# A cross-interaction network on eight cores: dense features padded to 128 rows, two idle matmuls dropped from the tail, and the last contraction copied out in two halves

## The chip, the cores and the metric

The kernel runs on one Trainium2 chip, as one program on all 8 cores. Each core takes 128 of the 1024 samples and shares nothing with the others. The time is device microseconds of the slowest core. Engines are named as the profile names them: PE is TensorE (matmuls), PEld its weight loads, DVE is VectorE, ACT is ScalarE, POOL is GpSimd and SP is SyncE, which here only starts transfers.

## The reference

39 embedding rows of 16 numbers are looked up for each sample. Three cross-interaction layers follow, and a small network on their sums and 16 dense features:

```
def _cin_layer(X0, Xi, W, b):
    Wr = W.reshape(H, F0_, Fi)
    return jnp.einsum('hjk,bjd,bkd->bhd', Wr, X0, Xi) + b[None, :, None]
X0 = e                                   # (1024, 39, 16)
for W, b in Ws:                          # three layers, H = 128
    Xi = _cin_layer(X0, Xi, W, b)
    res.append(Xi.sum(axis=2))
z = jnp.concatenate(res, axis=1)         # (1024, 384)
h = jnp.concatenate([z, dense_ctx], axis=1)          # (1024, 400)
h = jnp.maximum(h @ W_top1 + b_top1, 0.0)            # 512
h = jnp.maximum(h @ W_top2 + b_top2, 0.0)            # 256
y = h @ W_top3                                       # 1
```

## The kernel before

Each engine has one program written out by hand; semaphores alone order them. A core has 128 samples x 16 dimensions = 2048 columns, in `NT` = 16 groups of 128 columns (8 samples each).

**Head.** PE looks the small tables up with one-hot matmuls, GpSimd gathers the large ones, and the first layer's weights are folded. While PE has nothing to do, `warm` (L780) gives it matmuls of a tile of zeros whose result nobody reads.

**Middle.** For each group `g` the second layer (`layer1`, L893, L898, L901) runs 10 banks of 3 matmuls. ACT (L556) and DVE (L747 to L752) scale the banks by the embeddings and sum them, POOL adds up ACT's part. The result is the tile `x2`. In the last group DVE makes it: L760 adds POOL's sum and DVE's own, L763 folds the two halves and raises `x2_made`.

**Third layer.** It is summed over the 16 dimensions, so `contract(g)` (L910) forms for each group the products of `x2` and the embeddings, summed over the dimensions, as one 128x320 matmul into the bank `g_ps`. 320 is `FS` = 40 rows j of 8 samples, the 40th being the plain sum over the dimensions. ACT copies the bank to `g_sb` (`keep_g`, L563) and raises `g_kept`. When all 16 groups are there, 39 matmuls (L1007) contract `g_sb` with the third layer's weights.

**Tail.** PE's order is: `contract(14)`; `h1_first` for blocks 2, 3 and 0 of the first dense layer; 2 idle matmuls; `contract(15)`; `h1_first(1)`; the 39 matmuls L1007; the rest of the network (L1010, L1014, L1020, L1025). `h1_first(m)` is two matmuls: L992 with `z1` (128 rows contracted) and L993 with the dense features, `dense_sb` and `wt1d_sb`, which have 16 rows. Matmuls on 32-bit floats run as two passes, so the trace counts two records for each.

**Transfers.** SP issues the loads of the tail's weights (L394) when the first chunk of layer 1 stands, `wt1d` and `dense` among them, and then the third layer's weights in three pieces (L399), each of which waits for earlier ones in the count `late_loaded`. PE waits for all of them ahead of `h1_first(2)`.

Of the kernel before, what the change touches and what calls it, by code (L numbers as in the profile page):

```python
# [20 lines left out]
B, F, D, H = 1024, 39, 16, 128  # L21
BT = B // CORES
COLS = BT * D
NT = COLS // 128
SB = 128 // D
# [153 lines left out]
FS = F + 1  # L179
M1, M2 = 512, 256  # L180
C1, C2 = M1 // 128, M2 // 128

WARM = (4, 2)

W1_PIECES = ((0, 3), (3, 5), (5, 8), (8, 10))
# [3 lines left out]
def build(nc, a, y_out):  # L190
# [5 lines left out]
    ACT = mybir.ActivationFunctionType  # L196
# [3 lines left out]
    with ctx:  # L200
        def sb(name, shape, dt=fp32):
            return ctx.enter_context(nc.sbuf_tensor(name, shape, dt))

        def pb(name, shape):
            return ctx.enter_context(nc.psum_tensor(name, shape, fp32))

        def sem(name):
            return ctx.enter_context(nc.semaphore(name))
# [31 lines left out]
        w1_lo = sb("w1_lo", [H, F * H], fp32r)  # L240
        w2_sb = sb("w2_sb", [H, F, H])
        wt1_sb = sb("wt1_sb", [128, 3, M1])
        wt1d_sb = sb("wt1d_sb", [D, M1])
        dense_sb = sb("dense_sb", [D, BT])
        wt2_sb = sb("wt2_sb", [128, C1, M2])
        wt3_sb = sb("wt3_sb", [128, C2])
        bias = sb("bias", [128, 5 + C1 + C2])
# [15 lines left out]
        g_sb = sb("g_sb", [H, FS, BT])  # L263
# [16 lines left out]
        g_ps = pb("g_ps", [128, N])  # L280

        z3_ps, mlp_ps = y_ps[:, TURN, :], y_ps[:, TURN + 1, :]
# [72 lines left out]
        g_made = sem("g_made")  # L355
        g_kept = sem("g_kept")
# [114 lines left out]
        def _(act):  # L471
# [89 lines left out]
            def keep_g(g):  # L561
                act.wait_ge(g_made, g + 1)
                nc.scalar.activation(g_sb[:, :, SB * g:SB * (g + 1)], g_ps[:, 0:FS * SB].rearrange("k (j b) -> k j b", b=SB),  # L563
                                     ACT.Copy).then_inc(g_kept, 1)
# [33 lines left out]
                end = nc.scalar.activation(diag[:, (NT - 1) % 2, 0:F, b], x0_t[:, NT - 1, :], ACT.Copy, scale=mask[:, b:b + 1])  # L598
            end.then_inc(last_diag_made, 1)
            keep_g(NT - 2)  # L600
            keep_g(NT - 1)
            act.wait_ge(z3_made, 1)
            nc.scalar.activation(z3[:, :], z3_ps[:, 0:BT], ACT.Identity, bias=bias[:, 3 + C1 + C2:4 + C1 + C2]).then_inc(z3_kept, 1)
            act.wait_ge(h1_made, 1)
# [170 lines left out]
        def _(pe):  # L775
            mm = nc.tensor.matmul
            def warm(n, into=mlp_ps):

                for _ in range(n):
                    mm(into[:, 0:128], h1[:, 0, :], h1[:, 0, :], start=True, stop=True)  # L780

            pe.wait_ge(warm_made, 1)
            warm(WARM[0])

            pe.wait_ge(blocks_made, 2)
# [18 lines left out]
            def look_up(i):  # L805

                y, f0, f1, v = LOOKS[i]
                hots_ready((f1 - 1) // BC)
                for k, (piece, _) in enumerate(PIECES_A):
                    if f0 == piece:  # L810
                        pe.wait_ge(tab_a_loaded[k], 16)
                if f0 == NA:
                    pe.wait_ge(tab_b_loaded, 16)
                bank = x1_ps[:, :] if y == X1_BANK else y_ps[:, y, :]
                for f in range(f0, f1):
                    rows = tab_a[:, f, :] if v == VA else tab_b[:, f - NA, :]
                    end = mm(bank[:, (f - f0) * v * D:(f - f0 + 1) * v * D], one_hot[:, f, :], rows, start=True, stop=True)
                end.then_inc(looked_up, 1)
# [50 lines left out]
            def wait_read(m):  # L869

                g, n = divmod(m, NBANK)
                if n in act_banks(g):
                    pe.wait_ge(bank_scaled, scaled_to(g, n))
                else:
                    pe.wait_ge(stepped, steps_to(g, n))
# [122 lines left out]
            wait_read(ends[TURN + 1])  # L998
            h1_first(0)
            wait_read(ends[TURN])  # L1000
            warm(WARM[1], z3_ps)
            last(*which)
            contract(NT - 1)
            h1_first(1)
            pe.wait_ge(g_kept, NT)
            for j in range(F):
                end = mm(z3_ps[:, 0:BT], w2_sb[:, j, :], g_sb[:, j, :], start=j == 0, stop=j == F - 1)  # L1007
            end.then_inc(z3_made, 1)
            for m in range(C1):
# [86 lines left out]
```

## Time and profile before

| | us |
|---|---|
| median of 3 runs | 210.33 (209.82 to 211.45) |
| the profiled execution | 209.91 |
| its span on the slowest core (core 5) | 208.1 |
| span of the other cores | 205.9 to 207.8 |
| PE busy, core 5 | 196.4 (94% of the span) |
| VectorE, ScalarE, GpSimd busy | 135.9, 111.4, 132.1 |

The median is that of whole executions. The profiled execution is another one, 209.91 us, of which 208.1 us lie between the first and the last instruction of core 5. All times read from the trace are those of core 5 unless another core is named, counted from its span's start.

### The profile page before, as it was taken

Reading aid. Unit: us, or ns where it says so; the run is one execution under the profiler, and the core shown is the slowest. Engines: PE = TensorE matmul, PEld = TensorE weight load, DVE = VectorE, ACT = ScalarE, POOL = GpSimd, SP = SyncE. Lnnn points to the kernel's source line nnn. Section 1 sums busy time; section 2 is a strip of 40 time slices with the busy share of each in tenths; the row PEclk is TensorE's granted clock in tenths of the full one; section 3 lists DMA queues with packets and bytes.
Section 4 is the critical chain, followed back from the end, with each engine's and each line's share of the span. In section 5 each row is a group of like instructions: output and inputs, shape, how many; then the busy total and the mean of one; then the engine's idle time right before and its main releaser. Section 6 shows DMA issues by size and latency. Waiting matters only on the chain.

```text
span 208.1 us, 3112 instructions; the slowest of 8 cores (205.9 to 208.1 us)
## 1 busy us (share of the span) xinstructions
PE 196.4 (94%) x934; PEld 153.6 (74%) x934; DVE 135.9 (65%) x438; ACT 111.4 (54%) x359; POOL 132.1 (63%) x145
## 2 busy tenths in 40 slices
PE   5973999999999999999999999999999999999995
PEld 4853998655777677777777777777776778887993
DVE  2519957764956656767676767877777899775001
ACT  3520836425656566586656667726464575784012
POOL 3747661134859776979887697886847689883000
PEclk9997599999999999999999999999999999999999
DMA  5989400844400000000000000000000000000000
GB/s 114 260 218 300 138 0 2 254 167 170 164 0 0 2 3 2 0 0 0 5 0 0 0 0 2 0 3 0 0 0 0 8 0 0 0 0 0 3 0 0
DMA packets 3414, 9.45 MB, mean 45 GB/s; under 512 B 1099, under 2 KB 1484, under 8 KB 3398
## 3 DMA queue, kind: packets, MB, share of 16 engines
q1 hardware_dynamic: 2774, 8.87, 14.1%
q0 software_dynamic: 480, 0.12, 0.7%
q10 hardware_dynamic: 144, 0.26, 0.4%
q8 instruction: 7, 0.11, 0.2%
q14 instruction: 9, 0.07, 0.1%
HBM read 9.25 MB, written 0.00 MB: 44 GB/s over the span
## 4 chain that ended last, share of the span: by engine, by line
PE 81%; DVE 6%; ACT 4%; another core or an unknown queue 3%; issue 3%; DMA 2%; DVEq 0%
PE y_ps L901 16%; PE y_ps L893 16%; PE y_ps L898 16%; PE x_ps L867 11%; PE g_ps L780 5%; PE y_ps L1007 4%; PE g_ps L910 4%; PE g_ps L849 4%; ACT scaled L556 3%; DVE emb L641 2%; DMA ids_sb<-in_ids 2%; DVE scaled L630 1%; DVE acc L752 1%; DVE products L700 1%
## 5 line engine op out<-in xcount | busy, mean ns | idle before, releaser
L556 ACT ACTIVATE scaled<-y_ps,x_t 128x128 f32<-128x128 f32 x292 | 83.3, 368 | 56.1 <-PE y_ps L901 52.1
L752 DVE SCALAR_TENSOR_TENSOR acc<-y_ps,x_t,acc 128x128 f32<-128x128 f32 x300 | 84.5, 343 | 21.4 <-PE y_ps L901 20.4
L454 POOL TENSOR_TENSOR scaled<-scaled 128x512 f32<-128x512 f32 x57 | 73.3, 1285 | 36.8 <-ACT scaled L556 34.8
L893 PE MATMUL y_ps<-w_hi,x_hi 128*128 128x512 f32 (+1 forms) x160 | 72.8, 455 | 0.4 <-ACT x_hi L546 0.4
L901 PE MATMUL y_ps<-w_hi,x_lo 128*128 128x512 f32 (+1 forms) x160 | 62.6, 391 | 0.1
L898 PE MATMUL y_ps<-w_lo,x_hi 128*128 128x512 f32 (+1 forms) x160 | 62.3, 390 | 0.0
L893 PEld LDWEIGHTS y_ps<-w_hi,x_hi 128*128 128x128 f32 x160 | 30.1, 188 | 12.3 <-issue 3.5
L898 PEld LDWEIGHTS y_ps<-w_lo,x_hi 128*128 128x128 f32 x160 | 30.2, 189 | 10.3 <-issue 4.1
L901 PEld LDWEIGHTS y_ps<-w_hi,x_lo 128*128 128x128 f32 x160 | 30.1, 188 | 7.6 <-DVE x_lo L705 1.3
L867 PE MATMUL x_ps<-products,w_sb 117*128 117x512 f32 (+2 forms) x70 | 29.3, 510 | 0.0
L415 POOL DMA_INDIRECT emb<-in_tbl,ids_sb x15 | 15.0, 997 | 8.9 <-issue 3.5
L700 DVE TENSOR_TENSOR products<-l_left,g_ps 117x512 f32<-117x512 f32 (+2 forms) x28 | 17.3, 619 | 3.4 <-PE g_ps L849 3.4
L849 PE MATMUL g_ps<-xs,sel 78*117 78x512 f32 (+2 forms) x33 | 14.5, 439 | 0.8 <-ACT g_sb L563 0.7
L867 PEld LDWEIGHTS x_ps<-products,w_sb 117*128 117x128 f32 x70 | 12.4, 190 | 3.2
L446 POOL TENSOR_TENSOR diag<-x_t,consts 128x312 f32<-128x312 f32 x15 | 10.9, 725 | 5.1 <-ACT x_t L528 5.1
L747 DVE SCALAR_TENSOR_TENSOR acc<-y_ps,x_t,b_rows 128x128 f32<-128x128 f32 x16 | 5.6, 347 | 12.6 <-PE y_ps L901 12.1
L780 PE MATMUL g_ps<-h 128*128 128x128 f32 x64 | 10.4, 340 | 3.4 <-DVE emb L641 3.4
L780 PEld LDWEIGHTS g_ps<-h 128*128 128x128 f32 x64 | 10.1, 253 | 3.7 <-DVE emb L641 3.7
L458 POOL TENSOR_TENSOR scaled<-scaled 128x256 f32<-128x256 f32 x16 | 11.8, 736 | 1.3
L464 POOL TENSOR_TENSOR scaled<-scaled,acc 128x256 f32<-128x256 f32 x15 | 11.1, 738 | 1.2
L910 PE MATMUL g_ps<-diag,x 128*128 128x320 f32 x32 | 11.2, 432 | 0.0
L849 PEld LDWEIGHTS g_ps<-xs,sel 78*117 78x117 f32 x33 | 5.9, 178 | 5.0 <-ACT g_sb L563 2.4
(108 smaller groups left out, 157.8 us busy)
## 6 DMA issues: line engine op xcount, KB each, us to landing
w_sb<-in_w SPq DMA_DIRECT2D x3, 832.0 KB, 4.5
g_sb<-in_w SPq DMA_DIRECT2D x2, 768.0 KB
wt_sb<-in_wt SPq DMA_DIRECT2D x1, 768.0 KB, 4.9
w_sb<-in_tables SPq DMA_DIRECT2D x1, 640.0 KB
w_sb<-in_tables SPq DMA_DIRECT2D x1, 512.0 KB
g_sb<-in_w SPq DMA_DIRECT2D x1, 512.0 KB
wt_sb<-in_wt SPq DMA_DIRECT2D x1, 512.0 KB, 5.3
g_sb<-in_w SPq DMA_DIRECT2D x1, 448.0 KB
```

The costliest lines, as they stand in the source:

```text
L415: pool.indirect_dma_start(out=emb[:, n, :], out_offset=None, in_=a[f"tbl_{ORDER[n]}"], in_offset=bass.IndirectOffsetOnAxis(ap=ids_sb[:, n: ...
L454: nc.gpsimd.tensor_tensor(total, total, scaled[:, k, n, :], ALU.add).then_inc(pool_step, 1)
L556: end = nc.scalar.activation(scaled[:, g % 2, i, m * H:(m + 1) * H], y_ps[:, (NBANK * g + n) % YRING, m * H:(m + 1) * H], ACT.Copy, scale= ...
L700: nc.vector.tensor_tensor(products[:, t, 0:w], l0_left[:, q % 2, 0:w], spread_bank(q, t)[0:P0, 0:w], ALU.mult).then_inc(products_made, 1)
L752: nc.vector.scalar_tensor_tensor(into, y, x, into, ALU.mult, ALU.add).then_inc(stepped, 1)
L780: mm(into[:, 0:128], h1[:, 0, :], h1[:, 0, :], start=True, stop=True)
L849: mm(spread_bank(q, t)[0:P0, 0:w], sel[:, 1 + t, :], xs[:, at:at + w], start=True, stop=True).then_inc(spread_made, 1)
L867: mm(x1_ps[:, 0:WIDTH[q]], w0_sb[:, t, :], products[:, t, 0:WIDTH[q]], start=t == 0, stop=t == NT0 - 1).then_inc(products_used, 1)
L893: mm(out, hi, w1_hi[:, cols], start=True, stop=False)
L898: mm(out, hi, w1_lo[:, cols], start=False, stop=False)
L901: mm(out, lo, w1_hi[:, cols], start=False, stop=True).then_inc(y_made, 1)
L910: mm(g_ps[:, 0:FS * SB], x2[:, g % 2, :], diag[:, g % 2, :, :].rearrange("c j b -> c (j b)"), start=True, stop=True).then_inc(g_made, 1)
```

## The change

1. `wt1d_sb` and `dense_sb` get 128 rows in place of 16, as do their inputs: 112 rows of zeros are put under them. L993 contracts 128 rows, with the same result.
2. The two idle matmuls ahead of `contract(15)` are gone (`WARM` is now the 4 of the head alone).
3. ACT copies the bank of `contract(15)` in two instructions, rows j 0 to 19 and rows 20 to 39, and each raises `g_kept`. The first of the 39 matmuls waits for the first half, and the 21st (j = 20) for the second.

```
-WARM = (4, 2)
+WARM = 4
@@
-        wt1d_sb = sb("wt1d_sb", [D, M1])
-        dense_sb = sb("dense_sb", [D, BT])
+
+        wt1d_sb = sb("wt1d_sb", [128, M1])
+        dense_sb = sb("dense_sb", [128, BT])
@@
             keep_g(NT - 2)
-            keep_g(NT - 1)
+
+            act.wait_ge(g_made, NT)
+            g_last = g_ps[:, 0:FS * SB].rearrange("k (j b) -> k j b", b=SB)
+            for j0, j1 in ((0, FS // 2), (FS // 2, FS)):
+                nc.scalar.activation(g_sb[:, j0:j1, SB * (NT - 1):], g_last[:, j0:j1, :], ACT.Copy).then_inc(g_kept, 1)
@@
             wait_read(ends[TURN])
-            warm(WARM[1], z3_ps)
             last(*which)
             contract(NT - 1)
             h1_first(1)
             pe.wait_ge(g_kept, NT)
             for j in range(F):
+                if j == FS // 2:
+                    pe.wait_ge(g_kept, NT + 1)
                 end = mm(z3_ps[:, 0:BT], w2_sb[:, j, :], g_sb[:, j, :], start=j == 0, stop=j == F - 1)
@@
-        "wt1d": Wt1[3 * H:],
+        "wt1d": np.concatenate([Wt1[3 * H:], np.zeros((128 - D, M1), Wt1.dtype)], axis=0),
@@
-        own = {"ids": ids[mine], "dense": dense[mine].T}
+        own = {"ids": ids[mine], "dense": np.concatenate([dense[mine].T, np.zeros((128 - D, BT), dense.dtype)], axis=0)}
```

PE in the tail, before, from `contract(14)` to the first of the 39 matmuls. In the names, `x_ps` and `y_ps` are the banks of the dense layer, `z` is `z1` and `h` the tile of zeros; the brackets name semaphores.

```order
L910 MATMUL g_ps<-diag,x 128x320 [waits diag_made,x2_made,g_kept]
L992 MATMUL x_ps<-z,wt_sb 128x128 [waits z1_made,late_loaded]
L993 MATMUL x_ps<-dense_sb,wt1d_sb 128x128
L992 MATMUL x_ps<-z,wt_sb 128x128
L993 MATMUL x_ps<-dense_sb,wt1d_sb 128x128
L992 MATMUL y_ps<-z,wt_sb 128x128 [waits stepped]
L993 MATMUL y_ps<-dense_sb,wt1d_sb 128x128
L780 MATMUL y_ps<-h 128x128 [waits bank_scaled]
L780 MATMUL y_ps<-h 128x128
L910 MATMUL g_ps<-diag,x 128x320 [waits last_diag_made,x2_made,g_kept]
L992 MATMUL y_ps<-z,wt_sb 128x128
L993 MATMUL y_ps<-dense_sb,wt1d_sb 128x128
```

The same place now, from the third `h1_first` on; the changed kernel's line numbers are 5 or 6 higher (L997, L998 for L992, L993; L915 for L910; L1013 for L1007).

```order
L997 MATMUL y_ps<-z,wt_sb 128x128 [waits stepped]
L998 MATMUL y_ps<-dense_sb,wt1d_sb 128x128
L915 MATMUL g_ps<-diag,x 128x320 [waits x2_made,last_diag_made,g_kept,bank_scaled]
L997 MATMUL y_ps<-z,wt_sb 128x128
L998 MATMUL y_ps<-dense_sb,wt1d_sb 128x128
L1013 MATMUL y_ps<-g_sb,w_sb 128x128 [waits g_kept]
L1013 MATMUL y_ps<-g_sb,w_sb 128x128 x19
L1013 MATMUL y_ps<-g_sb,w_sb 128x128 [waits g_kept]
L1013 MATMUL y_ps<-g_sb,w_sb 128x128 x18
```

The idle pair is gone, its wait for `bank_scaled` has passed to `contract(15)`, and the 39 matmuls have a second wait after the 20th.

## Rows read from the trace of the kernel before

**Rows 1.** The page: PE's granted clock in 40 slices of 5.2 us (tenths).

```profile
PEclk9997599999999999999999999999999999999999
```

**Rows 2.** The chain of waits in order of time, the tail: start, length, what.

```profile
187.76 0.54 PE g_ps L910 x2
188.30 0.22 PE x_ps L992 x2
188.52 0.41 PE x_ps L993 x2
188.93 0.42 PE x_ps L992 x2
...
190.60 0.64 PE y_ps L780 x4
...
192.00 0.41 PE y_ps L993 x2
192.41 8.90 PE y_ps L1007 x78
201.32 0.45 PE y_ps L1010 x4
```

**Rows 3.** The timeline, PE's weight loads ahead of the last contraction: start, length.

```profile
190.11 0.29 PEld L993 LDWEIGHTS y_ps<-dense_sb,wt1d_sb 16*128 16x128 f32 x2
190.52 0.52 PEld L780 LDWEIGHTS y_ps<-h 128*128 128x128 f32 x4
190.97 0.30 PEld L910 LDWEIGHTS g_ps<-diag,x 128*128 128x128 f32 x2
```

**Rows 4.** The timeline, DVE and ACT around the last contraction, and PE's start after them.

```profile
190.06 0.29 DVE L763 TENSOR_TENSOR x<-acc 128x128 f32<-128x128 f32 x1
191.81 0.44 ACT L563 ACTIVATE g_sb<-g_ps 128x320 f32<-128x320 f32 x1 [2.77 <-PE g_ps L910]
192.34 0.71 PE L1007 MATMUL y_ps<-g_sb,w_sb 128*128 128x128 f32 x4
205.46 0.35 DVE L772 TENSOR_SCALAR h<-y_ps,bias 128x128 f32<-128x128 f32 x1 [1.71 <-PE y_ps L1020]
205.87 0.09 PEld L1025 LDWEIGHTS y_ps<-h,wt_sb 128*1 128x1 f32 x2 [0.35 <-DVE h L772]
```

**Rows 5.** Groups by shape, ACT's copies out of PSUM (count, busy us, mean ns).

```profile
L528 ACT ACTIVATE x_t<-g_ps 128x156 f32<-128x156 f32 x1 | 0.3, 301 | 0.4 <-PE g_ps L858 0.4
L521 ACT ACTIVATE l_left<-g_ps 117x128 f32<-117x128 f32 x1 | 0.3, 277 | 1.5 <-PE g_ps L849 1.5
```

**Rows 6.** Transfers: issues (KB each, us to landing), and SP's last loads.

```profile
w_sb<-in_w SPq DMA_DIRECT2D x3, 832.0 KB, 4.5
...
wt1d_sb<-in_wt1d SPq DMA_DIRECT2D x1, 32.0 KB, 4.9
...
42.98 9.53 SPq L399 DMA_DIRECT2D w_sb<-in_w  x3
```

**Rows 7.** Stretches, core 1 twice, core 2: busy of each engine, then PE's clock.

```profile
16.00:18.00 2.00, 1.19 (x6) 1.19 (x7) 1.97 (x13) 0.00 (x0) 1.46 (x3) 0.77 0.97 323
...
20.00:22.00 2.00, 1.86 (x14) 1.67 (x13) 1.87 (x4) 1.62 (x4) 1.54 (x2) 0.87 1.00 330
...
16.00:18.00 2.00, 1.34 (x9) 1.34 (x10) 2.00 (x13) 0.00 (x0) 1.67 (x2) 1.00 0.95 293
```

**Rows 8.** The timeline, PE after a gap in the head: cores 5, 1, 2.

```profile
13.89 0.39 PE L817 MATMUL y_ps<-w_sb,scaled 128*128 128x160 f32 x1 [1.14 <-issue]
...
16.82 2.59 PE L780 MATMUL g_ps<-h 128*128 128x128 f32 x11 [2.02 <-DVE emb L641]
...
16.66 2.58 PE L780 MATMUL g_ps<-h 128*128 128x128 f32 x16 [2.03 <-DVE emb L641]
```

**Rows 9.** One run of weight loads on core 5, seen from two starting points.

```profile
20.48 8.15 PEld L780 LDWEIGHTS g_ps<-h 128*128 128x128 f32 x53
...
24.11 4.52 PEld L780 LDWEIGHTS g_ps<-h 128*128 128x128 f32 x36
```

More of the change, by code:

```diff
@@ L782, in _ @@
             pe.wait_ge(warm_made, 1)
-            warm(WARM[0])
+            warm(WARM)
             pe.wait_ge(blocks_made, 2)
```

## The prediction, made before the changed kernel ran

> **What bounds the kernel now.** I read the page first, then the chain of waits, then the timeline of each engine in the last 20 us. The page has PE busy for 94% of the span, at full clock in all slices but two of the head [rows 1]. The chain of waits is PE almost throughout, and in the tail it is PE alone up to the dense layers [rows 2]. So the change must be judged where it lies: between the end of the second layer (187.76 in the chain, where `contract(14)` starts) and the first of the 39 matmuls (192.41), and by what releases each step there. What comes behind, 8.90 us for 78 passes of the 39 matmuls and the dense layers, keeps its instructions; it can only start earlier, unless the clock falls.
>
> **The step time in the tail.** The chain gives the steps, the timeline the records. In the chain a matmul of two passes takes 0.22 us where it follows others of 128 rows: L1010 has 4 passes in 0.45, L1007 78 in 8.90, which is 0.228 for two [rows 2]. L993, and each L992 behind an L993, takes 0.41 to 0.42. So each change between 16 rows and 128, in either direction, costs 0.19 us. The timeline shows where: after an L993 the next load starts only as that matmul's two passes are through, at 190.52 after 190.11, while two loads in a run of 128 rows are not held apart like that [rows 3].
>
> **Part 1, the rows of zeros.** The six matmuls from `h1_first(2)` to `h1_first(0)` take 0.22 + 5 x 0.416 = 2.30 us (188.30 to 190.60, rows 2). At 128 rows they take 0.22 + 5 x 0.228 = 1.36, and end at 189.66 in place of 190.60. The L993 of `h1_first(1)` (192.00, 0.41) saves 0.19 as well. The passes do not get longer for 128 rows: L992 has them and its 0.22 is the run's usual step.
> A rule speaks against this part. The Trainium skill, "TensorE: Matmul & The Clock Gate", section "LDWEIGHTS (loading the stationary operand)", says that a weight load is set by its columns, and that 32 rows take as long as 128; by that alone the padding would save nothing. Here the record of a 16-row load is as long as the others, and yet the step is 0.19 longer. "TensorEngine Tiling (Array Packing)", section "Key Properties", says that changing the tiling mode drains the engine; the trace agrees, if 16 rows count as such a mode, and I go by the rows.
> The transfers grow: `wt1d` from 32 to 256 KB [rows 6] and `dense`, a quarter of its columns, from 8 to 64 KB: 280 KB more ahead of the third layer's weights in SP's queue. A piece of those, 832 KB, lands 4.5 us after its issue [rows 6], 185 KB per us, so they come 1.5 us later. They were issued by 42.98 + 9.53 = 52.5 us, hence are there by 57 now and by 59 then, and PE first asks for them at 188. The 130 us between hide it; without that cover it would be the 1.5 us. I take 0. SP's queue has only the output behind them.
>
> **Part 2, no idle pair.** It takes 0.64 of the chain, but its loads begin at 190.52 and those of the contraction at 190.97 [rows 3], so removing it alone lets `contract(15)` go 0.45 us earlier, not 0.64: the rest is pipeline that whoever comes next after an L993 pays.
>
> **What is late next.** With both, PE is free at 189.66, and `contract(15)` waits for `x2`. DVE's L763 runs from 190.06 to 190.35 [rows 4]; nothing in the change moves DVE or POOL. From the end of a DVE instruction to PE's load it takes 0.06 us (205.81 to 205.87, rows 4). So the contraction's load starts at 190.41 in place of 190.97, **0.56 us** earlier. With the padding alone the idle pair would end by about 190.1, still ahead of `x2`, so either edit finds most of its gain taken by the other: 0.94 and 0.45 are offered, 0.56 is taken. Nothing is queued behind this wait that anybody else needs; `h1_first(1)` fits in while ACT copies.
>
> **Part 3, two halves.** Before, ACT's copy starts at 191.81, for 0.44 [rows 4]. Now it starts 0.56 earlier, at 191.25. A copy of 320 columns takes 0.44 and one of 156 columns out of the same bank 0.30 [rows 5]; half the bank is 160 columns, so I take 0.30. It ends at 191.55, and with 0.06 for the semaphore the first of the 39 starts at **191.61** in place of 192.34 [rows 4]. PE itself is ready: the contraction's own step is 0.54 (187.76 to 188.30, rows 2), and its matmul follows the load by 0.10, so `h1_first(1)` begins at about 191.05, takes 2 x 0.228 and is through at 191.51. The copy decides by 0.10. The second half is in by 191.9, and the 21st matmul comes 20 x 0.228 = 4.6 us after the first, so its wait costs nothing; such a satisfied wait stands ahead of every bank of the second layer, too. One more ACT instruction lies beside nothing, since ACT then waits 9 us.
> Bounds of the copy: 0.28, as a 117x128 copy takes [rows 5], and 0.44, the whole bank's. They give 0.75 and 0.59.
>
> **The sum.** 192.34 - 191.61 = **0.73 us**: 0.56 from the earlier contraction, 0.14 from the shorter copy, 0.03 from slack in which PE was the later of the two before. Against its own time of 209.91 us the profiled execution would be 209.18. The median shown is 210.33, 0.42 above it, so I give 210.33 - 0.73 = **209.6 us**, a change of 0.35%. A measurement of this kernel can tell about 1% (2.1 us) from no change, so this counts as no change.
>
> **The rivals.**
> *The padding buys nothing.* If the 0.19 belong to something else than the rows (the second operand's tile, the accumulation into one half of a bank), PE still ends the six matmuls at 190.60. Then only the idle pair counts: the contraction starts 0.45 earlier, `h1_first(1)` takes its old time, and PE is the later one again at the first of the 39: 0.45 us, 209.9. For it speaks that L992 and L993 also differ in their operands; against it, that L1010 and L1007 change operands and banks as well and keep 0.22. This is also what the page's rule on loads would give, named above: 209.9.
> *The clock falls in the gap.* This one ends slower. The idle pair filled a place in which PE now does nothing from about 189.7 to 190.4, 0.75 us. In the head the clock fell to its lower level on core 1 after a gap of 2.02 us; on core 2 it stayed at full after 2.03 us, and on core 5 after 1.14 us, in the third slice [rows 1, 7, 8]. At the lower level, of 1.2 GHz, where core 5's fifth slice lies [rows 1], weight loads follow each other every (24.11 - 20.48) / (53 - 36) = 0.214 us [rows 9] in place of 0.114. On core 1 the stretch from 16 to 18 has a mean of 0.77 and that from 20 to 22 of 0.87 [rows 7], so the clock was low for 0.9, 2.0 and 0.5 us, 3.4 in all: 16 passes, each 0.10 longer, or 1.6 us. If it happened here, the 39 matmuls would pay it on that core: 210.33 - 0.73 + 1.6 = 211.2, and if the clock stayed down for all 78 + 24 passes to the end, about 10 us more, 219.8. It decides from the gap: below 1.14 us no row shows a fall, and 0.75 is below it, with a busy PE on both sides. The Trainium skill, same page on TensorE, section "What's actually happening", has it that activity releases the throttle and that idling is the default; the rows show both.
> *The halves don't help.* If a 160-column copy takes what 320 take, or the first matmul waits for both, it is 0.59: 209.7. It hardly differs.
> *The head decides.* The cores span 205.9 to 208.1 us and the runs 209.82 to 211.45, and this comes from the gathers and the clock in the head, which the change doesn't touch. A median of few runs may move by half a us or more on that account, either way, and so hide the whole gain.
>
> **How the numbers follow.** The sum as worked out, 0.59 to 0.75 us: chance 0.72. Padding for nothing, 0.45: 0.14. The clock falls for a stretch: 0.04, most of it within 1%. Something that I don't see in the middle or the head, or a shifted median, by over a us: 0.10, in equal parts. The range takes in all between the gain of 0.75 and that of 0.45, with 0.6 to 0.7 on either side for the head: 208.9 to 210.6. Faster by over 1%: 0.05; within 1%: 0.91; slower: 0.04, half of it the clock.
>
> **What the profile after would show.** Part 1: L997 and L998 in steps of 0.22 to 0.23 in the chain; if they stay at 0.41, the rival is right. Part 2: no L780 behind 31 us, a gap of about 0.75 us on PE ahead of L915, put down to DVE's L763, and the chain passing through DVE there. Part 3: two copies of 128x160 with about 0.30 us for the first, and 1.2 us from the load of `contract(15)` to the first L1013 in place of 1.37. The time from the end of L763 to the first L1013 should be 1.26 us in place of 1.99. Granted clock 1.00 from 188 to the end on all cores. The prediction is wrong if that clock is lower, if DVE's L763 comes later against the end of the second layer than now, or if the spans move in the head by more than the gain.

## The result, and the profile after

| | before | changed |
|---|---|---|
| median, 22 runs each | 209.96 us | 209.39 us |
| lowest | 209.57 | 208.94 |
| ratio | | 0.9968, 95% interval 0.9953 to 0.9982 |
| profiled execution | 209.91 | 209.01 |
| its slowest core's span | 208.1 (core 5) | 207.2 (core 6) |

The change is worth 0.32%, or 0.67 us of 209.96, with an interval of 0.38 to 0.99 us: a real gain, and far below the 1% by which the chances were set. The forecast was 209.6 us. One execution of the kernel before and two of the changed one took over 230 us; the ratio compares the others. From here on, "before" is always the same kernel; where experiments give a ratio, it was run beside them on the same chip.

The interval is too wide to tell a gain of 0.73 from one of 0.55. The traces can, because the tail repeats to 0.01 us on all eight cores. I use one measure for every kernel: **the stretch**, from the start of `contract(14)`'s matmul record to the start of the first of the 39 matmuls. Before, it is 4.74: the chain's first row in the tail [rows 2] has its record at 187.60, and the first of the 39 starts at 192.34 [rows 4].

```profile
187.60 0.70 PE L910 MATMUL g_ps<-diag,x 128*128 128x320 f32 x2
```

The timeline of the changed kernel, core 6, the same place (start, length, what, idle time before and its releaser). It answers to [rows 3, 4]:

```profile
187.28 0.70 PE L915 MATMUL g_ps<-diag,x 128*128 128x320 f32 x2
...
187.82 0.39 PE L997 MATMUL x_ps<-z,wt_sb 128*128 128x128 f32 x2
...
188.04 0.39 PE L998 MATMUL x_ps<-dense_sb,wt1d_sb 128*128 128x128 f32 x2
...
188.94 0.39 PE L998 MATMUL y_ps<-dense_sb,wt1d_sb 128*128 128x128 f32 x2
...
189.76 0.29 DVE L768 TENSOR_TENSOR x<-acc 128x128 f32<-128x128 f32 x1
190.28 0.30 PEld L915 LDWEIGHTS g_ps<-diag,x 128*128 128x128 f32 x2 [1.15 <-issue]
190.31 0.78 PE L915 MATMUL g_ps<-diag,x 128*128 128x320 f32 x2 [0.99 <-DVE x L768]
...
191.13 0.50 ACT L606 ACTIVATE g_sb<-g_ps 128x160 f32<-128x160 f32 x2 [2.39 <-PE g_ps L915]
...
191.48 5.74 PE L1013 MATMUL y_ps<-g_sb,w_sb 128*128 128x128 f32 x49
```

The stretch is now 191.48 - 187.28 = 4.20 us, and 4.19 to 4.20 on the other cores: **0.54 us gained there, not 0.73**. The records of L997 and L998 start 0.22 us apart. PE then idles for 0.99 us, until DVE's L768. The new thing to see is between L768's end, 189.76 + 0.29 = 190.05, and the weight load of `contract(15)` at 190.28: 0.23 us, where 0.06 was expected from [rows 4].

The chain of waits, answering to [rows 2], now leaves PE in the tail and passes through DVE:

```profile
189.76 0.30 DVE x L768
190.06 0.25 issue
190.31 0.78 PE g_ps L915 x2
191.09 0.22 PE y_ps L997 x2
191.31 0.22 PE y_ps L998 x2
191.53 8.92 PE y_ps L1013 x78
```

"issue" is time in which PE waits for nothing that the profile shows. This 0.25, of which 0.03 lie between the load and the matmul, is where the missing part of the gain went. What follows is unchanged: 8.92 for the 78 passes, against 8.90. The page has the clock, answering to [rows 1], the copies by shape answer to [rows 5] and SP's last loads to [rows 6]:

```profile
PEclk9998799999999999999999999999999999999999
```

```profile
L606 ACT ACTIVATE g_sb<-g_ps 128x160 f32<-128x160 f32 x2 | 0.5, 300 | 2.4 <-PE g_ps L915 2.4
```

```profile
44.99 9.04 SPq L400 DMA_DIRECT2D w_sb<-in_w  x3
```

The clock is full through the tail, a copy of 160 columns takes 0.30, and the last weights are issued by 54.0 us in place of 52.5, 1.5 later and 130 us before their use.

The spans differ by 0.9 us: 0.54 in the stretch, 0.3 ahead of it (187.28 against 187.60, the head, two different cores). So a span alone would have overstated the gain.

### The profile page after: what moved, and what is told of

It reads as the page before. It is cut to its first block, busy times and chain, and to the rows that moved or that the text cites. A ratio compares the mean times of both kernels' runs of the same rounds, so it can differ in the third digit from the quotient of the medians.

```text
span 207.2 us, 3106 instructions; the slowest of 8 cores (204.9 to 207.2 us)
## 1 busy us (share of the span) xinstructions
PE 195.2 (94%) x930; PEld 152.8 (74%) x930; DVE 136.0 (66%) x438; ACT 111.4 (54%) x360; POOL 132.0 (64%) x145
## 4 chain that ended last, share of the span: by engine, by line
PE 83%; DVE 7%; ACT 5%; issue 3%; DMA 2%; DVEq 0%; ACTq 0%
PE y_ps L906 16%; PE y_ps L898 16%; PE y_ps L903 15%; PE x_ps L872 11%; PE g_ps L785 5%; PE y_ps L1013 4%; PE g_ps L915 4%; PE g_ps L854 4%; PE y_ps L822 3%; ACT scaled L557 3%; DVE acc L757 3%; DVE emb L646 2%; DMA ids_sb<-in_ids 2%; DVE products L705 1%; PE y_ps L846 1%
## 5 line engine op out<-in xcount | busy, mean ns | idle before, releaser
L785 PEld LDWEIGHTS g_ps<-h 128*128 128x128 f32 x64 | 9.6, 225 | 5.1 <-DVE emb L646 4.6
L915 PE MATMUL g_ps<-diag,x 128*128 128x320 f32 x32 | 11.3, 434 | 1.0 <-DVE x L768 1.0
```

Of the source, the lines that this page charges most:

```text
L915: mm(g_ps[:, 0:FS * SB], x2[:, g % 2, :], diag[:, g % 2, :, :].rearrange("c j b -> c (j b)"), start=True, stop=True).then_inc(g_made, 1)
```

## Experiments

All are edits of the changed kernel, and their diffs are against it. The middle of each is the same; the stretch is read from the trace of its profiled execution, and rows are those of its slowest core unless another is named. "Release" is the time from the end of DVE's fold, which raises `x2_made`, to the weight load of `contract(15)`.

| kernel | stretch | release | ratio to before [95%] |
|---|---|---|---|
| before | 4.74 | PE is late, not waiting | |
| changed | 4.20 | 0.23 | 0.9968 [0.9953, 0.9982] |
| e1, rows of zeros alone | 4.17 | 0.07 | 0.9977 [0.9955, 0.9999] |
| e2, no idle pair alone | 4.36 | 0.23 | 0.9985 [0.9954, 1.0016] |
| e3, halves alone | 4.75 | PE is late | 1.0013 [0.9977, 1.0049] |
| e4, one wait left | 4.02 | 0.06 | 0.9972 [0.9954, 0.999] |
| e5, waits turned | 4.08 | 0.12 | one run |
| e6, 64 rows | 4.37 | 0.23 | one run |
| e7, 65 rows | 4.19 | 0.23 | one run |
| e10, rows and halves, pair kept | 4.03 | 0.07 | 0.9957 [0.9929, 0.9985] |
| e11, two banks | 3.75 | 0.06 | 0.9935 [0.9905, 0.9965] |
| e12, small part first | 3.58 | 0.06 | 0.9922 [0.9894, 0.995] |

### Each part alone: e1, e2, e3

The rows of zeros alone, `e1_pad_only`:

```
-            act.wait_ge(g_made, NT)
-            g_last = g_ps[:, 0:FS * SB].rearrange("k (j b) -> k j b", b=SB)
-            for j0, j1 in ((0, FS // 2), (FS // 2, FS)):
-                nc.scalar.activation(g_sb[:, j0:j1, ...], g_last[:, j0:j1, :], ACT.Copy).then_inc(g_kept, 1)
+            keep_g(NT - 1)
@@
             wait_read(ends[TURN])
+            warm(2, z3_ps)
             last(*which)
@@
-                if j == FS // 2:
-                    pe.wait_ge(g_kept, NT + 1)
```

> The rows of zeros alone; the idle pair and the whole copy stay as before. I read the time from the start of contract(14)'s matmul to the start of the first of the 39 matmuls: 4.74 us before (187.60 to 192.34), 4.20 with the whole change. If L993 costs its extra 0.19 us because of its 16 rows, its steps fall to 0.22 us, PE has done the idle pair before x2 is there, and the stretch is 4.35 us, a gain of 0.39, ratio 0.998. If the rows don't matter, the steps stay at 0.41 and the stretch at 4.74, ratio 1.000.

The timeline, core 6, from the idle pair on:

```profile
190.61 0.61 PE L782 MATMUL y_ps<-h 128*128 128x128 f32 x4
...
191.20 0.29 DVE L765 TENSOR_TENSOR x<-acc 128x128 f32<-128x128 f32 x1
191.56 0.30 PEld L912 LDWEIGHTS g_ps<-diag,x 128*128 128x128 f32 x2 [0.54 <-issue]
...
192.41 0.44 ACT L564 ACTIVATE g_sb<-g_ps 128x320 f32<-128x320 f32 x1 [2.22 <-PE g_ps L912]
...
192.90 0.74 PEld L1009 LDWEIGHTS y_ps<-g_sb,w_sb 128*128 128x128 f32 x6 [0.27 <-ACT g_sb L564]
```

The stretch is 4.17, 0.57 less than before, with the idle pair still there and the copy still whole. This one edit brings what all three together bring, and its release is 191.56 - 191.49 = 0.07. I had expected 4.35, with the release of 0.23 of the changed kernel, so this was missed by 0.18: the first sign that the 0.23 is not what a gap costs. The median was 210.16 against 210.14 while the paired ratio is 0.9977: whole runs scatter by more than this effect, and the stretch is the better witness.

No idle pair alone, `e2_no_idle_only` (16 rows again, the whole copy, no pair):

```
-        wt1d_sb = sb("wt1d_sb", [128, M1])
-        dense_sb = sb("dense_sb", [128, BT])
+        wt1d_sb = sb("wt1d_sb", [16, M1])
+        dense_sb = sb("dense_sb", [16, BT])
...
+            keep_g(NT - 1)
```

> The idle pair alone is gone; 16 rows and the whole copy stay. By the rows of before the next weight load takes the pair's place, 0.45 us earlier, and 16-row steps stay at 0.41: stretch 4.29 us, ratio 0.998. If the pair's whole 0.64 us in the chain were to be had, 4.10 us.

The stretch is 4.36 (4.43 on core 7), 0.38 less than before, where 0.45 was offered and 4.29 expected. Here, too, the release is 0.23 us; behind the 16-row matmul the load could have started 0.07 earlier. On core 7 the clock fell in the tail of this execution (last section).

The halves alone, `e3_halves_only` (16 rows and the idle pair again):

```
+        wt1d_sb = sb("wt1d_sb", [16, M1])
+        dense_sb = sb("dense_sb", [16, BT])
@@
             wait_read(ends[TURN])
+            warm(2, z3_ps)
             last(*which)
```

> The copy in two halves alone. In the kernel before PE came to the 39 matmuls as late as the copy did (its last 16-row step ended at 192.41 in the chain, the copy at 192.25), so the earlier half finds PE busy: 4.74 us, at best 4.71, ratio 1.000. If the copy alone decided, 4.60 us.

4.75, nothing gained. The timeline shows why:

```profile
191.85 0.50 ACT L606 ACTIVATE g_sb<-g_ps 128x160 f32<-128x160 f32 x2 [2.77 <-PE g_ps L915]
...
191.97 0.48 PE L998 MATMUL y_ps<-dense_sb,wt1d_sb 16*128 16x128 f32 x2
...
192.38 1.83 PE L1014 MATMUL y_ps<-g_sb,w_sb 128*128 128x128 f32 x14
```

The first half is there at 192.15, and PE is late: the 16-row matmul of `h1_first(1)` starts at 191.97 and takes its 0.41. The halves pay only once the rows of zeros have made that matmul short.

### Where the 0.17 us went: e4, e5, e10

```
e1, e10 (pair kept)   wait [last_diag_made, x2_made]   matmul [g_kept]
changed, e2           wait [x2_made]   wait [last_diag_made, g_kept]   matmul [bank_scaled]
e5 (waits turned)     wait [last_diag_made]   wait [x2_made, g_kept]   matmul [bank_scaled]
e4, e11, e12          matmul [x2_made]
```

Both have records in the trace: in the changed kernel, on core 6, `x2` is done at 190.05, the two wait instructions start at 190.09 and 190.20, and the load at 190.28.

`e4_one_wait` takes all waits but `x2_made` ahead of the earlier `h1_first(0)`:

```
-                else:
-                    pe.wait_ge(last_diag_made, 1)
@@
             wait_read(ends[TURN + 1])
-            h1_first(0)
             wait_read(ends[TURN])
             last(*which)
+            pe.wait_ge(last_diag_made, 1)
+            h1_first(0)
             contract(NT - 1)
```

> The changed kernel, with three of the four waits ahead of contract(15) (the bank's, the last copy's and the diagonal's) moved ahead of h1_first(0), so that it waits for x2 alone. In the changed kernel its load starts 0.22 us after the end of DVE's L768, where 0.06 was forecast. Theory: several waits ahead of one matmul are worked off in turn by PE's sequencer, some of them behind the one that releases. Then the load starts 0.06 after L768 and the stretch from contract(14) to the first of the 39 is 4.03 us in place of 4.20. Rival: the 0.22 is what a contraction costs after a gap on PE, whatever it waits for: 0.22 and 4.20 stay. The ratio to the kernel before is 0.996 by the theory and 0.997 by the rival, which the times can hardly tell apart.

```profile
190.39 0.29 DVE L768 TENSOR_TENSOR x<-acc 128x128 f32<-128x128 f32 x1
190.74 0.30 PEld L913 LDWEIGHTS g_ps<-diag,x 128*128 128x128 f32 x2 [0.62 <-DVE x L768]
```

The release is 190.74 - 190.68 = 0.06, the value forecast from [rows 4], and the stretch is 4.02: 0.72 less than before, against a forecast of 0.73. `h1_first(0)` now starts 0.28 us later behind the moved waits, which costs nothing, since it is done 0.4 us ahead of `x2`.

`e5_two_waits` leaves every wait where it is and only names `x2_made` behind `last_diag_made`:

```
-                pe.wait_ge(x2_made, g + 1)
                 if g < NT - 1:
+                    pe.wait_ge(x2_made, g + 1)
                     pe.wait_ge(diag_made, g + 1)
                 else:
                     pe.wait_ge(last_diag_made, 1)
+                    pe.wait_ge(x2_made, g + 1)
```

> The changed kernel with the two waits of contract(15) on the diagonal and on x2 in the other order, so that the one on x2 stands last of the two. Theory: it is the whole wait instruction behind the release that costs 0.16 us. Then the load starts 0.07 us after the end of DVE's L768, as with the padding alone (0.07), and the stretch from contract(14) to the first of the 39 is 4.04. Rival: it is the number of waits, four, or of wait instructions, two: then 0.22 and 4.20 as in the changed kernel.

```profile
190.12 0.29 DVE L768 TENSOR_TENSOR x<-acc 128x128 f32<-128x128 f32 x1
190.52 0.30 PEld L916 LDWEIGHTS g_ps<-diag,x 128*128 128x128 f32 x2 [1.04 <-issue]
```

The release is 190.52 - 190.41 = 0.11 here and 0.11 to 0.12 on the other cores, the stretch 4.08. So 0.12 of the lost 0.17 us come back from the order of two lines alone. The theory had all of it come back, 0.07 and 4.04, and missed by 0.04: the wait instruction behind the released one is most of the loss, and something small remains with the one ahead of it.

`e10_pad_halves` is the changed kernel with the idle pair put back:

```
             wait_read(ends[TURN])
+            warm(2, z3_ps)
             last(*which)
```

> The changed kernel with the idle pair back: rows of zeros and two halves of the copy, but the two idle matmuls ahead of contract(15) stay, and with them the bank's wait, which they carry. Theory: the pair costs nothing once the rows are padded, as DVE is later than it, and removing it is what puts one more wait instruction behind the one that x2 releases. So the load starts 0.07 us after the end of DVE's last instruction, the first of the 39 comes 4.03 us after contract(14) in place of 4.20, and the ratio to the kernel before is 0.9965 or a little lower, no worse than the whole change. Rival: the pair delays the contraction, as it did before, and the stretch is over 4.20.

```profile
190.13 0.29 DVE L768 TENSOR_TENSOR x<-acc 128x128 f32<-128x128 f32 x1
190.49 0.30 PEld L915 LDWEIGHTS g_ps<-diag,x 128*128 128x128 f32 x2 [0.54 <-issue]
```

Read on core 0, because core 6, the slowest, lost its time in the head of this execution, at a clock of 0.54 from 29 to 44 us. The release is 0.07 and the stretch 4.03 to 4.04 with the pair, 4.19 to 4.20 without: **part 2 of the change costs 0.16 us** when the other parts are there. The work it removes was hidden, the wait it moves is not. From e1 to e10 the halves bring 0.14, as worked out.

### How many rows: e6 and e7

`e6_rows64` and `e7_rows65` put zeros up to 64 and 65 rows in place of 128:

```
-        wt1d_sb = sb("wt1d_sb", [128, M1])
-        dense_sb = sb("dense_sb", [128, BT])
+        wt1d_sb = sb("wt1d_sb", [64, M1])
+        dense_sb = sb("dense_sb", [64, BT])
```

> The changed kernel, with the dense features and their weights padded to 64 rows only. If what costs is a switch between the full array and a part of it, 64 rows switch as 16 did: L997 and L998 in steps of 0.41 us. Then the six matmuls ahead of contract(15) end 2.30 us after they begin, later than x2, and the stretch is 4.37 us, as with no idle pair and 16 rows. If it were the number of idle rows, half the rows would bring about half of the 0.19: steps of 0.32.

> The same with 65 rows, one more. If what costs is the switch to a part of the array, 65 rows don't fit into half of it, so the steps are 0.22 us as with 128 and the stretch is 4.20 us. If the cost follows the number of rows, 65 rows do as 64 do.

The timelines, e6 first:

```profile
189.11 0.48 PE L998 MATMUL x_ps<-dense_sb,wt1d_sb 64*128 64x128 f32 x2
189.52 0.49 PE L997 MATMUL x_ps<-z,wt_sb 128*128 128x128 f32 x2
```

```profile
188.68 0.39 PE L998 MATMUL x_ps<-dense_sb,wt1d_sb 65*128 65x128 f32 x2
...
188.90 0.39 PE L997 MATMUL x_ps<-z,wt_sb 128*128 128x128 f32 x2
```

64 rows step by 0.41 and the next by 0.42 (the following L998 starts at 189.94), like 16; 65 rows step by 0.22, like 128. Operands, banks and accumulation are the same in both, so it is the count of rows and nothing else; of the four counts run, the two up to half the array are slow and the two above it are not. The Trainium skill, "TensorEngine Tiling (Array Packing)", section "Tiling Modes", lists tiles of 64 and of 32 rows beside the full 128, and its "Key Properties" say that a change of mode drains the engine; the traces agree in the counts that are slow and in a cost of 0.19 us for a change in either direction, though they don't show what the engine does in it. The rival "the padding buys nothing" is out.

### How long a gap the clock stands: e8 and e9

One more instruction on DVE ahead of its last sum makes `x2` late, and nothing else: it adds the second layer's weights to themselves into `products`, which nobody reads any more. `e8_gap3` (e9 has 2 in place of 4):

```
+                    dve.wait_ge(products_used, NT0 * Q)
+                    nc.vector.tensor_tensor(products[:, 0:4, :], ...w1_hi..., ...w1_hi..., ALU.add)
                     dve.wait_ge(pool_step, POOL_STEPS)
```

> The changed kernel, with one more vector instruction (117x2048, some 2.2 us, its result unused) ahead of L765 in the last group, so that x2 comes later and PE's gap ahead of contract(15) grows from about 1.0 to about 3 us. What is asked is the clock: in the head it fell to its lower level after gaps of 2.02 us on one core and stayed at full after 2.03 on another. If a gap in the tail does as one in the head, most cores show a granted clock below 1.00 behind it, and the 78 passes of the 39 matmuls take more than 8.92 us there, up to 1.6 us more for each stretch of 3.4 us at the lower level; the stretch to the first of the 39 grows by the length of the new instruction. If the clock stays at 1.00 the 78 passes keep 8.92 us on all cores.

> As the run with a gap of 3 us, with a vector instruction of half the size (117x1024, about 1.15 us), so that PE's gap ahead of contract(15) is about 2.1 us. With 3 us the clock fell on all eight cores, with 1.0 us, in the changed kernel, on none; in the head gaps of 2.0 us gave both. If the length of the gap alone decides, some cores show a fall here and others none, and a core without one has 8.92 us for its 78 passes. If what mattered were a gap in the tail as such, the change's own 1.0 us would have been luck and all eight cores fall here.

With e8 the gap on PE is 2.98 to 3.01 us, and the clock fell on all eight cores. The stretch became 6.19 to 7.10 and the 39 matmuls took 9.3 to 10.8 us in place of 8.97; the one run took 213.89, against 210.36 for before beside it. Core 5, with the columns of [rows 7], each row a stretch with the busy time of each engine and then PE's clock:

```profile
188.00:190.00 2.00, 1.55 (x13) 1.31 (x11) 2.00 (x7) 0.96 (x5) 1.14 (x2) 1.00 0.00 0
190.00:192.00 2.00, 0.00 (x0) 0.00 (x0) 1.97 (x3) 0.00 (x0) 0.00 (x0) 0.89 0.00 0
192.00:194.00 2.00, 1.46 (x4) 1.10 (x5) 0.28 (x1) 0.01 (x1) 0.00 (x0) 0.50 0.00 0
...
196.00:198.00 2.00, 2.00 (x11) 2.00 (x11) 0.00 (x0) 0.00 (x0) 0.00 (x0) 0.50 0.00 0
198.00:200.00 2.00, 2.00 (x19) 2.00 (x18) 0.00 (x0) 0.00 (x0) 0.00 (x0) 0.91 0.00 0
```

With e9 the gap is 1.92 us (1.94 on core 6, 1.96 on core 7), and the clock fell on two cores, 5 and 7, where the 39 matmuls took 10.6 and 9.6. Cores 0 to 4 had the same 1.92 as core 5 and kept it, so at this size the length of the gap alone doesn't decide. Since the slowest core sets the time, and here it was core 5, two of eight are enough: 211.24 us in the one run, against 210.44. The rows show the gap on core 5, and what the clock does on it right after:

```profile
190.85 0.78 PE L917 MATMUL g_ps<-diag,x 128*128 128x320 f32 x2 [1.92 <-DVE x L770]
```

```profile
192.00:194.00 2.00, 2.00 (x11) 1.98 (x11) 0.00 (x0) 0.16 (x1) 0.00 (x0) 0.60 0.03 8
194.00:196.00 2.00, 2.00 (x13) 2.00 (x12) 0.00 (x0) 0.00 (x0) 0.00 (x0) 0.55 0.00 0
```

The clock rival was a true mechanism that a gap of this kernel's size did not set off: with 0.86 to 0.99 us no core fell in the changed kernel, e5 or e7, 24 cores in one execution of each. Between 0.99 and 1.92 nothing was measured. Nor is a short gap a guarantee, as core 7 of e2 shows (last section).

### A better version: e11 and e12

With `x2` as the bound, what counts is the way from `x2` to the first of the 39: one release, the matmul of 320 columns, the copy of the first half, and `h1_first(1)` beside it. `e11_two_banks` takes `h1_first(1)` ahead of `contract(15)`, where PE is idle anyway, and splits the contraction itself into two matmuls of 160 columns into two banks, each copied as it is done; the waits stand ahead as in e4:

```
+        last_banks = (g_ps[:, :], y_ps[:, 0, :])
@@
+            for half, (j0, j1) in enumerate(((0, 20), (20, FS))):
+                act.wait_ge(g_made, NT + half)
+                nc.scalar.activation(g_sb[:, j0:j1, ...], last_banks[half][...], ACT.Copy).then_inc(g_kept, 1)
@@
             wait_read(ends[TURN])
+            wait_read(ends[0])
             last(*which)
-            contract(NT - 1)
+            pe.wait_ge(last_diag_made, 1)
             h1_first(1)
+            contract(NT - 1)
```

> A further step on the changed kernel. contract(15) waits for x2 alone (its other waits stand ahead of h1_first(1), which is moved in front of it into PE's gap), and it is done as two matmuls of 160 columns, the second into another bank of PSUM, so that ACT can copy the first while PE works on the second. From the rows with one wait: the load 0.06 us after the end of DVE's L768, 0.10 to the matmul, 0.27 for two passes of 160 columns in place of 0.54, then ACT's copy. Expected: the stretch from contract(14) to the first of the 39 is 4.02 - 0.27 = 3.75 us, a ratio to before of 0.995. If ACT's start hangs on something else than the end of the passes, 4.02 and 0.996.

The stretch is 3.75 and the ratio 0.9935. In `e12_small_first` the first part has 8 rows j (64 columns) and the second 32; the ninth matmul waits for the second part:

```
-            for half, (j0, j1) in enumerate(((0, 20), (20, FS))):
+            for half, (j0, j1) in enumerate(((0, 8), (8, FS))):
```

> The same with unequal parts: the first matmul and copy take 8 of the 40 rows (64 columns), the second the other 32. Two passes of 64 columns are bound by their weight loads, 0.22 us in place of 0.27, and the copy of 64 columns should take about 0.25 in place of 0.30. Expected: a stretch of 3.65 us and a ratio of 0.995; the second copy (256 columns, 0.40) is in before the 9th matmul, 1.8 us after the first. If it is not, the 39 matmuls take longer than 8.92 us.

```profile
190.13 0.29 DVE L769 TENSOR_TENSOR x<-acc 128x128 f32<-128x128 f32 x1
...
190.48 0.43 PE L915 MATMUL g_ps<-diag,x 128*128 128x64 f32 x2 [0.33 <-DVE x L769]
...
190.75 0.65 PE L915 MATMUL y_ps<-diag,x 128*128 128x256 f32 x2
190.95 0.22 ACT L606 ACTIVATE g_sb<-g_ps 128x64 f32<-128x64 f32 x1 [1.83 <-PE g_ps L915]
...
191.24 1.93 PE L1015 MATMUL y_ps<-g_sb,w_sb 128*128 128x128 f32 x15
191.44 0.38 ACT L606 ACTIVATE g_sb<-y_ps 128x256 f32<-128x256 f32 x1 [0.26 <-PE y_ps L915]
```

From `x2` at 190.42 to the first of the 39 at 191.24 it takes 0.82 us, against 1.43 in the changed kernel. The second part is copied by 191.82, before the ninth matmul, 8 x 0.228 = 1.8 us behind the first, asks for it, and the 39 take 8.96 us, against 8.97 before. The stretch is 3.58, where 3.65 was expected (in part because the copy took 0.22 and not 0.25), and 1.16 less than before; the whole kernel is at 0.9922 [0.9894, 0.995], with the lowest median of all, 208.99 us.

## Why the prediction was right, and where it was not

**The time.** Forecast 209.6 with a range of 208.9 to 210.6, measured 209.39; forecast change 0.35%, measured 0.32%. That is nearer than it deserves: in the tail, where the sum was made, the gain was 0.54 and not 0.73. The other 0.13 us between that and the measured 0.67 lie inside the interval of 0.38 to 0.99 and need no cause. The time itself owes something to luck as well: it was counted from a median of 3 runs, 210.33, and over 22 runs the kernel before stands at 209.96. That base was 0.37 too high, and the gain too large by 0.16 against the difference of the medians, 0.57; the two errors partly cancel. From 209.96 the same sum gives 209.23.

**The step of 16 rows: right.** 0.41 became 0.22 for every L998 and every L997 behind one; e1 took the whole gain with it, and e6 and e7 show that it is the rows.

**One bound behind two edits: right.** Either edit alone finds most of it: 0.57 and 0.38, together 0.54. After them PE waits for DVE, as forecast, and the chain passes through L768.

**From `x2` to the contraction: the step that failed.** "From the end of a DVE instruction to PE's load it takes 0.06 us", with 0.56 us as its result, was taken from a matmul with one wait and applied to one with four. It is 0.23, and DVE's fold ended 0.02 later against `contract(14)` on the two cores read (2.75 to 2.77 us behind it on all cores of both kernels), so this term is (190.97 - 187.60) - (190.28 - 187.28) = 0.37 and not 0.56. With the 0.14 and the 0.03 it makes the measured 0.54. The prediction said that nothing is queued behind this wait that anybody else needs. What it missed stood in the change's own list of waits: `bank_scaled` had passed to `contract(15)`, and the wait for `x2_made` is the first there. e4, with one wait, gives 0.06 and 4.02; e10, with the pair back, 0.07 and 4.03. With either the sum holds: 0.72 and 0.71.

**The gap: mis-sized.** 0.75 was said and 0.99 measured: 0.17 of the difference is that release, and the rest is mostly the 0.03 from the load to the matmul and the fold's 0.02. No core fell with it; e9 and e8 measure gaps with which some and all do.

**The copy in halves: right in size and condition.** 0.30 us for 160 columns, 0.14 gained from e1 to e10. And 0.00 by itself in e3, since PE is the later one; the 0.03 of slack named in the sum was that.

**Transfers: right.** 1.5 us later, seen and hidden.

**The rivals.** Padding for nothing: refuted by e1 and e7. Halves that don't help: refuted by e10. The head: the base of 3 runs was off by 0.37 us, half of the forecast gain, as this rival said that a median of few runs might be; whether that came from the head is not shown. With 22 runs of each the gain stands clear of it. The clock: not here, see e8 and e9.

## What to carry to other kernels

An idle matmul, or any hidden work, may carry a wait; when it is removed, look at which instruction inherits that wait, and have the wait that ends last stand alone on the instruction that needs it, the satisfied ones ahead of earlier work. When two edits shorten the same path to one event that neither moves, their gains don't add: ask what is late next, and go on shortening from that event, as the small first part does. Let the rows contracted not alternate on the critical path between at most 64 and more than 64, as 16 or 64 did here with 128; the zeros under the short operand cost nothing here, since the 1.5 us of their transfer had 130 us of cover.

## What was not expected of the hardware

- **Waits in a queue cost their own time, even when satisfied.** From the release to PE's load: 0.06 us where the matmul alone waits, 0.07 with one wait instruction that holds the last semaphore, 0.11 to 0.12 with the same after another one, and 0.23 with a further wait instruction behind the one that was released. Why a wait instruction that stands ahead of the released one should add 0.05 is open; it had been satisfied for long.
- **The clock can fall without a gap.** In e2, on core 7 alone, it fell though PE had been busy for 19.98 of the 20 us from 170 to 190, with matmuls in steps of 0.41 at their end:

```profile
188.00:190.00 2.00, 1.98 (x11) 1.30 (x10) 0.71 (x2) 0.12 (x1) 0.00 (x0) 1.00 0.00 0
190.00:192.00 2.00, 2.00 (x10) 1.81 (x10) 0.00 (x0) 0.32 (x1) 0.00 (x0) 0.57 0.04 8
192.00:194.00 2.00, 2.00 (x12) 2.00 (x12) 0.00 (x0) 0.00 (x0) 0.00 (x0) 0.57 0.00 0
```

  From 194 on it is at 1.00 again. The 39 matmuls took 10.5 us there, 1.5 more. In the profiled executions of the other kernels with a gap of 1 us or less (before, changed, e1, e3 to e7, e10 to e12) no core of 88 shows it in the tail. The other seven cores of e2 and the eight of e6 have the same steps, core 6 of e2 the same 19.98 us, and they kept the clock. So what brought it about is open; no run was made for it.
- **The slow level comes in a piece once it has come.** In the stretches shown of e8 and e9, and on the other cores that fell, it lasted from about 3 to about 7 us and then rose while PE was busy; it cost 0.4 to 1.8 us in the 39 matmuls.
